# Image 0 in pairs of chunks: wider instructions, a third silu place in PSUM, a third stage buffer, sums of one part on TensorE and new orders on all engines

## The chip, the cores and the metric

The kernel runs on the 8 cores of one Trainium2 chip. The batch has 16 images, each core takes 2 of them, and the cores exchange nothing. The metric is the device time of the slowest core in microseconds (us).

## The reference, cut to what matters

Two layers on x of shape (16, 256, 128, 128), each a group normalization, a "convolution" and a residual sum:

```python
# layer 0
x = x + silu(scale * concat(haar_conv(gn(x)[:, :64]), gn(x)[:, 64:]) + shift)
# layer 1
x = x + einsum('oi,bihw->bohw', W, gn(x))
# gn: 32 groups of 8 channels, mean and variance over all pixels of an image
# haar_conv: 4 kinds of 16 channels; Haar forward, a 3x3 (or 1x3, 3x1) depthwise filter, Haar inverse
# W = softplus(P) * mask + 1e-3 * eye        (256 x 256)
```

Both normalizations need sums over a whole image before the next step can start: the statistics of x before any silu, those of x1 = x + silu(...) before any product of layer 1.

## The kernel before, in words

**Tiles.** An image (n = 0 or 1) is cut into chunks of 128 partitions x 1024 f32 (512 KB). Part A holds the 64 Haar channels (8 chunks, the image's upper half in partitions 0 to 63, the lower half, turned, in 64 to 127), part D the last 64 channels (8 chunks, in the same way), part C the 128 channels between (16 chunks). Chunks lie in slots of `xs_all` and `last_c`.

**Layer 0 of one image.** `bn` takes statistics of a chunk on VectorE (DVE), two instructions of 512 columns. Part D of image 0 is measured on ScalarE (ACT) instead, by `measure_d`, with one pass of Square and one of Identity per chunk, each summing as it goes (L606). `stats` turns sums into group means by a small matmul on TensorE (PE, L442), `scales` makes the affine factors from them. `haar` on DVE makes the Haar band of an A chunk in two steps, a vertical one (L840; some are made on GpSimd (POOL), by `vertical`, L685 and L687) and one across (L845). `conv` on PE is the 9-tap filter as 9 matmuls for two chunks (L436), `edges` corrects its rim on DVE (L872). Then `silu_a`, `silu_d`, `silu_c` on ACT (L581, L590), an addition to x (`add` on DVE, L885 and L891, or `copy` on POOL, a DMA that accumulates, L697), and a square with a running sum (ACT L612 or DVE L900). `stats2_ad` and `stats2_c` turn those into the second normalization, `weights_ad` and `weights_c` scale W's columns with it (`lhs`), with the residual's identity added in.

**Layer 1.** One output tile e (of 32 per image) is 128 output channels x 1024 pixels. It is the sum of `product_t` (parts A and D, L467) and `product_c` (part C, L475) in one of three PSUM buffers `mm0` to `mm2` (a ring), then `empty` (ACT L642 or DVE L1017) adds a bias and moves it into one of two buffers of `stage`, and `store` writes it to HBM. `result` in the tables means both products. Image 0's products are f32. For image 1, x1 and the weights are split into a high and a low fp32r part (`high`, ACT L633, `low`, DVE L995), and each product is three passes.

**What sets the order.** Nothing is scheduled when the kernel is built: each engine has a table (`ACT_ORDER`, `DVE_ORDER`, `PE_ORDER`, `POOL_ORDER`) that lists its steps one after another, and each step waits for semaphores of the steps it needs. SP's loads and stores are written in program order. An engine whose step waits holds everything behind it. The silu of an image 0 chunk goes to `mm0` or `mm1` if DVE adds it, else to one of three SBUF buffers (`silu_at`). Image 1's A loads start right behind image 0's; the last 19 loads of image 1 wait until products of image 0 are done and slots are free (`LOADS_AFTER`: after every fourth tile, three or four chunks).

Where the work of both images meets:

```python
for e in range(OUTS):
    store(0, e)
    if e % 4 == 2:
        sp.wait_ge(mm_done, e + 2)
        for part, q in LOADS_AFTER[e // 4]:
            load(part, 1, q)
```

Of the kernel before, what the change touches and what calls it, by code (L numbers as in the profile page):

```python
# [20 lines left out]
P = 128  # L21
# [12 lines left out]
STAGES = 2  # L34
# [4 lines left out]
PART_PIXELS = (PIXELS // 2, PIXELS // 2, PIXELS)  # L39

# [19 lines left out]
def slot_tables():  # L60
    a = [[q for q in range(POS)], [SPARE + q for q in range(POS)]]
    d = [[POS + q for q in range(POS)], None]
    c = [[2 * POS + k for k in range(PLACES)], None]
    freed = [s for q in range(POS) for s in (a[0][q], d[0][q], c[0][2 * q], c[0][2 * q + 1])]

    late = [(D, q) for q in range(AFTER_CONV, POS)] + [(C, k) for k in range(PLACES)]
    d[1] = [SPARE + POS + q for q in range(AFTER_CONV)] + freed[:POS - AFTER_CONV]
    c[1] = freed[POS - AFTER_CONV:len(late)]
    loads = [[] for _ in range(POS)]
    for i, chunk in enumerate(late):  # L70
        loads[i // 4].append(chunk)
    return a, d, c, loads


SLOT_A, SLOT_D, SLOT_C, LOADS_AFTER = slot_tables()


FIRST_LOADS = [(A, 0), (A, 1), (D, 0), (A, 2), (A, 3), (D, 1), (A, 4), (A, 5), (D, 2),
               (A, 6), (A, 7), (D, 3), (D, 4), (D, 5), (D, 6), (D, 7)]


def steps(text):
# [7 lines left out]
    measure_d0 1 0 2 3 4 5 7 6, silu_a0 0 1, exponentials0 0, silu_d0 0, silu_a0 2, silu_d0 6, square_a0 1 0,  # L90
    silu_a0 3, silu_d0 4, silu_a0 4, silu_d0 7, square_d0 4, square_a0 2 4, silu_a0 5 6, square_a0 3, silu_a0 7,
    silu_d0 5, square_d0 0 6, silu_d0 3, square_a0 6 5, silu_d0 2 1, square_d0 7, silu_c0 0 12 4, square_d0 1,
    silu_c0 15 10, square_d0 3, silu_c0 14, square_a0 7, silu_c0 6 8 13, square_c0 10, silu_c0 1 9, square_c0 8,
    silu_c0 3 5, square_c0 12, silu_c0 7, square_c0 13, silu_c0 2 11, square_c0 0 9 7 3 11, empty0 0 1 2 3 4 5,
    silu_a1 0 1 2 3 4 5, empty0 9 10, silu_d1 0, silu_a1 6, silu_d1 3, square_a1 1, silu_d1 5 1, empty0 12,
    silu_d1 4, square_d1 3, empty0 13 14, silu_a1 7, empty0 15, square_d1 5, silu_d1 6, empty0 16, square_a1 0,
    silu_d1 7 2, square_d1 0, empty0 17 18, square_d1 1 2, square_a1 7 2, square_d1 7, empty0 20, square_d1 6,
    square_a1 6 3, empty0 21, square_a1 4, silu_c1 0 8 6 1 3, empty0 23, silu_c1 12 14 11 13 7 15 2, square_c1
    1, high1 0, square_c1 13, high1 1, silu_c1 10, square_c1 14, silu_c1 5 4, square_c1 8 2, empty0 28,
    square_c1 7, silu_c1 9, square_c1 5 10 9, high1 2, empty0 30 31, high1 3, empty1 0, high1 4 5 6 7 8 9,  # L100
    empty1 5 6, high1 10 11, empty1 8, high1 12 13, empty1 9, high1 14 15 16 17, empty1 14, high1 18 19 20 21,
    empty1 17, high1 22 23, empty1 20, high1 24 25 26 27 28 29, empty1 25, high1 30, empty1 26, high1 31, empty1
    28
# [1030 lines left out]
```

## Time and profile before

| | us |
|---|---|
| median of 3 runs | 357.59 (357.35 to 360.14) |
| the profiled execution | 357.19 |
| its span, first to last instruction of the slowest core | 355.4 |
| spans of the 8 cores | 343.8 to 355.4 |

The span is cut into three stretches by what PE may do: up to about 124 us layer 0 of image 0, then its 32 tiles while layer 0 of image 1 runs on the other engines, and from about 254 us the 32 tiles of image 1. In the profile, times are us unless marked ns; PE, DVE, ACT, POOL and SP are the five engines; "[2.73 <-PE mm L436]" behind a row is the engine's idle time before it and what ended it. An f32 matmul stands as two records.

### The profile page before, as it was taken

Reading aid. Unit: us, or ns where it says so; the run is one execution under the profiler, and the core shown is the slowest. Engines: PE = TensorE matmul, PEld = TensorE weight load, DVE = VectorE, ACT = ScalarE, POOL = GpSimd, SP = SyncE. Lnnn points to the kernel's source line nnn. Section 1 sums busy time; section 2 is a strip of 40 time slices with the busy share of each in tenths; the row PEclk is TensorE's granted clock in tenths of the full one; section 3 lists DMA queues with packets and bytes.
Section 4 is the critical chain, followed back from the end, with each engine's and each line's share of the span. In section 5 each row is a group of like instructions: output and inputs, shape, how many; then the busy total and the mean of one; then the engine's idle time right before and its main releaser. Section 6 shows DMA issues by size and latency. Waiting matters only on the chain.

```text
span 355.4 us, 3687 instructions; the slowest of 8 cores (343.8 to 355.4 us)
## 1 busy us (share of the span) xinstructions
PE 295.3 (83%) x1148; PEld 153.6 (43%) x1148; DVE 283.2 (80%) x552; ACT 235.2 (66%) x364; POOL 24.3 (7%) x33
## 2 busy tenths in 40 slices
PE   0458686407989599999989849999799999999995
PEld 0223232103434244433433313344477777777773
DVE  5788699699999889897969768999967548575753
ACT  4269999799999233378969877899633653453440
POOL 2321000002321000000000000011000000000000
PEclk9996988957999999999999987999899999999999
DMA  7999999975999536788879772399524353544345
GB/s 181 326 331 325 343 317 346 311 234 97 194 194 183 178 118 181 278 226 308 236 256 290 238 276 80 146 249 209 215 105 174 146 236 125 231 179 177 143 180 209
DMA packets 22163, 77.95 MB, mean 219 GB/s; under 512 B 2432, under 2 KB 3456, under 8 KB 22144
## 3 DMA queue, kind: packets, MB, share of 16 engines
q1 hardware_dynamic: 19552, 68.28, 55.1%
q0 software_dynamic: 2592, 9.44, 14.1%
q8 instruction: 9, 0.15, 0.2%
q14 instruction: 10, 0.08, 0.1%
HBM read 34.58 MB, written 33.55 MB: 192 GB/s over the span
## 4 chain that ended last, share of the span: by engine, by line
PE 44%; DVE 25%; DMA 18%; issue 5%; ACT 4%; SPq 2%; DVEq 0%; ACTq 0%
PE mm L475 20%; PE mm L467 18%; DMA out_x<-stage 11%; DMA xs_all<-in_x 7%; PE mm L436 6%; DVE junk_dve L900 4%; DVE bnst L779 4%; DVE xs_all L891 3%; SPq L381 2%; DVE stage L1017 2%; DVE xs_all L885 2%; ACT stage L642 2%; DVE xs_all L840 2%; DVE small_values L733 1%; DVE xs_all L845 1%
## 5 line engine op out<-in xcount | busy, mean ns | idle before, releaser
L436 PE MATMUL mm<-xs_all,lhs 128*128 128x512 f32 x96 | 51.7, 696 | 21.1 <-DVE xs_all L845 15.5
L779 DVE BATCH_NORM_STATS2 bnst<-xs_all 128x6 f32<-128x512 f32 x100 | 62.1, 680 | 7.4 <-DMA xs_all<-in_x 7.4
L642 ACT ACTIVATE stage<-mm,small_values 128x1024 f32<-128x1024 f32 x32 | 35.3, 1108 | 44.7 <-DMA out_x<-stage 19.4
L467 PE MATMUL mm<-xs_all,lhs 64*128 64x512 f32 x256 | 61.8, 615 | 2.1 <-ACT stage L642 2.1
L633 ACT ACTIVATE parts<-xs_all 128x1024 fp32r<-128x1024 f32 x32 | 32.4, 1050 | 36.8 <-PE mm L467 36.7
L995 DVE TENSOR_TENSOR parts<-xs_all,parts 128x1024 fp32r<-128x1024 f32 x32 | 38.5, 1220 | 20.6 <-ACT parts L633 20.6
L1017 DVE TENSOR_SCALAR stage<-mm,small_values 128x1024 f32<-128x1024 f32 x32 | 40.8, 1281 | 13.3 <-PE mm L475 6.3
L467 PE MATMUL mm<-parts 64*128 64x512 f32 x384 | 50.4, 409 | 0.0
L475 PE MATMUL mm<-parts 128*128 128x512 f32 x192 | 48.5, 401 | 0.0
L612 ACT ACTIVATE junk<-xs_all 128x1024 fp8e4<-128x1024 f32 x42 | 44.1, 1050 | 3.5 <-DVE xs_all L891 1.5
L590 ACT ACTIVATE silu<-xs_all,small_values 128x1024 f32<-128x1024 f32 x34 | 41.8, 1231 | 5.5 <-DVE small_values L827 2.8
L467 PEld LDWEIGHTS mm<-parts 64*128 64x128 f32 x384 | 35.8, 190 | 13.5 <-issue 4.9
L436 PEld LDWEIGHTS mm<-xs_all,lhs 128*128 128x128 f32 x96 | 21.0, 225 | 47.6 <-issue 25.6
L475 PEld LDWEIGHTS mm<-parts 128*128 128x128 f32 x192 | 34.8, 188 | 12.4 <-issue 4.9
L467 PEld LDWEIGHTS mm<-xs_all,lhs 64*128 64x128 f32 x256 | 23.3, 190 | 37.0 <-issue 33.2
L475 PE MATMUL mm<-xs_all,lhs 128*128 128x512 f32 x80 | 37.2, 606 | 1.2 <-DVE lhs L983 1.2
L697 POOL DMA_DIRECT2D xs_all<-silu x15 | 13.1, 876 | 193.8 <-ACT silu L590 193.8
L606 ACT ACTIVATE junk<-xs_all 128x1024 fp8e4<-128x1024 f32 x16 | 16.9, 1057 | 12.7 <-DMA xs_all<-in_x 11.9
L475 PE MATMUL mm<-last_c,lhs 128*128 128x512 f32 x48 | 24.2, 647 | 0.0
L475 PEld LDWEIGHTS mm<-xs_all,lhs 128*128 128x128 f32 x80 | 14.3, 189 | 22.7 <-issue 20.7
L442 PE MATMUL scratch<-small_values,cn 128*128 128x2 f32 x12 | 2.8, 303 | 25.3 <-DVE small_values L800 23.4
L891 DVE TENSOR_TENSOR xs_all<-xs_all,silu 128x1024 f32<-128x1024 f32 x19 | 22.5, 1218 | 1.7 <-ACT silu L590 1.6
(118 smaller groups left out, 283.6 us busy)
## 6 DMA issues: line engine op xcount, KB each, us to landing
out_x<-stage SPq DMA_DIRECT2D x64, 512.0 KB, 2.8
xs_all<-in_x SPq DMA_DIRECT2D x58, 512.0 KB, 12.6
xs_all<-silu POOLq DMA_DIRECT2D x15, 512.0 KB, 5.3
last_c<-in_x SPq DMA_DIRECT2D x6, 512.0 KB, 19.3
last_c<-silu POOLq DMA_DIRECT2D x3, 512.0 KB, 6.0
stage<-in_P_t SPq DMA_DIRECT2D x1, 256.0 KB, 19.4
stage<-in_mask_t SPq DMA_DIRECT2D x1, 256.0 KB, 16.7
stage<-in_eye_t SPq DMA_DIRECT2D x1, 256.0 KB, 16.2
```

What stands on the lines that cost most here:

```text
L436: last = pe.matmul(conv_bank(pb), tap_matrix(tap), cpad[:, pb * BROWS + dy:pb * BROWS + dy + BROWS, dx:dx + QW], start=tap == 0, stop=tap ...
L467: last = pe.matmul(buffer[:, a * HALF:(a + 1) * HALF], lhs_of[lanes, 1 + i, m * P:(m + 1) * P], chunk[lanes, :], start=first and i == 0, s ...
L475: last = pe.matmul(buffer[:, a * HALF:(a + 1) * HALF], lhs_of[:, 0, m * P:(m + 1) * P], chunk, start=first, stop=last_of_unit)
L590: act.activation(silu_unit(name, n, q), chunk_of(part, n, q), ACT.Silu, scale=pas_s[:, n, part:part + 1], bias=pas_b[:, n, part:part + 1], ...
L606: act.activation(junk[:, :], chunk_of(D, n, q), function, saturate=False, accum_out=d_sums[:, k, q:q + 1]).then_inc(d_measured, 1)
L612: act.activation(junk[:, :], at_slot(slot), ACT.Square, saturate=False, accum_out=squares[:, n, column:column + 1]).then_inc(squared_act, 1)
L633: act.activation(in_two(high_tile(j)), halves(LAST, j)[0], ACT.Identity).then_inc(high_ready, 1)
L642: act.activation(stage[:, at % STAGES, :], mm[at % RING][:, :], ACT.Identity, bias=bias[:, n, e % 2:e % 2 + 1]).then_inc(emptied_act, 1)
L779: last = dve.bn_stats(bnst[:, bn_at[part] + 2 * q + h, :], chunk_of(part, n, q)[:, h * HALF:(h + 1) * HALF])
L891: dve.tensor_tensor(x1, x1, silu_unit(name, n, k), ALU.add).then_inc(added_dve, 1)
L995: dve.tensor_tensor(in_two(low_tile(j)), halves(LAST, j)[0], in_two(high_tile(j)), ALU.subtract) \
L1017: dve.tensor_scalar(stage[:, at % STAGES, :], mm[at % RING][:, :], bias[:, n, e % 2:e % 2 + 1], None, ALU.add) \
```

## The change

For image 0 silu, add, copy and square take two neighbouring chunks in one instruction of 2048 columns (`GRAIN = (2, 1)`, `tile_of`), and `silu_a` a whole conv block of 512 columns four times. These wide silus have three places: the first two silu buffers, both `stage` buffers, and `mm0` with `mm1` (`silu_places`). DVE's squares write their product back over the silu's place, so that `junk_dve` goes. Part D of image 0 is measured by Square alone on ACT, and its plain sums are made on PE, by a matmul with the averaging matrix into one PSUM bank, summed over all chunks (`sums`), which `stats` then reduces on DVE. After the first four tiles a third stage buffer is used, the slot of image 0's first A chunk; so each late load comes one place later against `mm_done`. SP gets an order table of its own, and all tables are new; 13 vertical Haar steps stand on POOL (4 before), products of layer 1 stand in groups instead of one tile after the other. Accumulating copies are five wide ones of image 0 (thirteen narrow before) and six narrow ones of image 1 (five before).

```diff
-STAGES = 2
+STAGES, MORE_STAGES = 2, 1
+GRAIN = (2, 1)
+SILU_UNITS = 3
...
 POOL_ORDER = steps("""
-    vertical0 0 1 4 6, copy_d0 7 5 2, copy_c0 0 4 15 14 6 13 9 3 7 2, copy_c1 7 2 10 5 4
+    vertical0 0 2 4 5 6 7, vertical1 0, copy_d0 3, vertical1 1 2 3 4 5, copy_c0 3 4, vertical1 6, copy_c0 5 2,
+    copy_c1 7 2 6 12 3 11
 """)
...
+def silu_places():
+
+    places, last_use = {}, {"psum": -3, 0: -2, 1: -1}
+    for at, step in enumerate(SILUS):
+        if step[1] == LAST:
+            places[step] = [t for t in SILUS if t[1] == LAST].index(step) % SILU_UNITS
+            continue
+        allowed = ("psum", 0, 1) if added_by_dve(step) else (0, 1)
+        places[step] = min(allowed, key=lambda place: last_use[place])
+        last_use[places[step]] = at
+    return places
...
         def silu_unit(*step):
-            space, r = silu_at(step)
-            return silu[:, r, :] if space == "sbuf" else mm[r][:, :]
+            place = PLACE_OF[step]
+            if step[1] == LAST:
+                return silu[:, place, :]
+            if place == "psum":
+                return mm_all[:, 0:2 * CHUNK]
+            return (stage if place else silu)[:, 0:2, :].rearrange("p a w -> p (a w)")
...
+        def stage_of(at):
+
+            return at % STAGES if at < 2 * STAGES else (at - 2 * STAGES) % (STAGES + MORE_STAGES)
...
+        def stage_buffer(at):
+            b = stage_of(at)
+            return stage[:, b, :] if b < STAGES else at_slot(STAGE_SLOTS[b - STAGES])
...
+                if n and part == D and EARLY_D <= q < AFTER_CONV:
+
+                    sp.wait_ge(conv_done, IMAGES * PAIRS)
+                elif n and (part, q) in LATE:
+
+                    sp.wait_ge(mm_done, (LATE.index((part, q)) + MORE_STAGES) // 4 * 4 + 4)
...
+            def sums(part, q):
+
+                of = SUMS["adc"[part]]
+                pe.wait_ge(x_in[0][part][q], 16)
+                for h in range(2):
+                    last = pe.matmul(sums_bank(part), grp_half, chunk_of(part, 0, q)[:, h * HALF:(h + 1) * HALF],
+                                     start=(of[0][2], 0) == (q, h), stop=(of[-1][2], 1) == (q, h))
+                if of[-1][2] == q:
+                    last.then_inc(summed["adc"[part]], 1)
...
-            def measure_d(n, q):
-
-                act.wait_ge(x_in[n][D][q], 16)
-                for k, function in enumerate((ACT.Square, ACT.Identity)):
-                    wait_junk()
-                    act.activation(junk[:, :], chunk_of(D, n, q), function, saturate=False,
-                                   accum_out=d_sums[:, k, q:q + 1]).then_inc(d_measured, 1)
-                    junk_writes.append(d_measured)
...
+                    dve.tensor_reduce(rest[:, 1:2], columns[:, 0:len(of)], AX.X, ALU.add)
+                    small(dve.tensor_reduce(rest[:, 0:1], sums_bank(part), AX.X, ALU.add))
...
-                dve.scalar_tensor_tensor(out=junk_dve[:, :], in0=x1, scalar=1.0, in1=x1, op0=ALU.mult, op1=ALU.mult,
-                                         saturate=False, accum_out=squares[:, n, column:column + 1]).then_inc(squared_dve, 1)
+                x1, column, name = tile_of(part, n, k), (0, POS, 2 * POS)[part] + k, "silu_" + "adc"[part]
+                wait_added(dve, (name, n, k))
+                dve.scalar_tensor_tensor(out=silu_unit(name, n, k), in0=x1, scalar=1.0, in1=x1, op0=ALU.mult, op1=ALU.mult,
+                                         accum_out=squares[:, n, column:column + 1]).then_inc(squared_dve, 1)
```

How the orders move, at three places. First TensorE at the start of the program, before: the four conv blocks of image 0 (into `mm`) with the small statistics matmuls (into `scratch`) between.

```order
L436 MATMUL mm<-xs_all,lhs 128x512 x6
L436 MATMUL mm<-xs_all,u 128x512 x3
L442 MATMUL scratch<-small_values,cn 128x2
L436 MATMUL mm<-xs_all,lhs 128x512 x6
L436 MATMUL mm<-xs_all,u 128x512 x3
L442 MATMUL scratch<-small_values,cn 128x2
L436 MATMUL mm<-xs_all,lhs 128x512 x6
L436 MATMUL mm<-xs_all,u 128x512 x3
```

The same place now; `bias_scratch<-xs_all,cn` are the sums of part D.

```order
L512 MATMUL mm<-xs_all,lhs 128x512 x6
L512 MATMUL mm<-xs_all,u 128x512 x3
L492 MATMUL bias_scratch<-xs_all,cn 128x512 x2
L518 MATMUL scratch<-small_values,cn 128x2
L512 MATMUL mm<-xs_all,lhs 128x512 x6
L512 MATMUL mm<-xs_all,u 128x512 x3
L492 MATMUL bias_scratch<-xs_all,cn 128x512 x14
L518 MATMUL scratch<-small_values,cn 128x2
L512 MATMUL mm<-xs_all,lhs 128x512 x6
L512 MATMUL mm<-xs_all,u 128x512 x3
```

Sixteen matmuls of 512 columns came in, fourteen of them between the second conv block and part D's statistics, with the third conv block behind them.

Second VectorE just ahead of the statistics of image 0's part C (`BN_AGGR`), before; `xs_all<-xs_all,cn 128x512` is a vertical Haar step that DVE makes itself, `128x4x64` the step across.

```order
L779 BN_STATS bnst<-xs_all 128x6 x2
L840 SCALAR_TENSOR_TENSOR xs_all<-xs_all,cn 128x512
L845 SCALAR_TENSOR_TENSOR xs_all<-xs_all,cn 128x4x64
L779 BN_STATS bnst<-xs_all 128x6 x2
L885 SCALAR_TENSOR_TENSOR xs_all,x1_sums<-mm0,xs_all 128x1024
L779 BN_STATS bnst<-last_c 128x6 x2
L885 SCALAR_TENSOR_TENSOR xs_all,x1_sums<-mm1,xs_all 128x1024
L779 BN_STATS bnst<-xs_all 128x6 x2
L779 BN_STATS bnst<-last_c 128x6 x4
L840 SCALAR_TENSOR_TENSOR xs_all<-xs_all,cn 128x512
L845 SCALAR_TENSOR_TENSOR xs_all<-xs_all,cn 128x4x64
L799 BN_AGGR small_values<-bnst 128x2
```

And now.

```order
L865 BN_STATS bnst<-xs_all 128x6 x2
L984 TENSOR_TENSOR xs_all<-xs_all,silu 128x2048
L865 BN_STATS bnst<-last_c 128x6 x2
L865 BN_STATS bnst<-xs_all 128x6 x2
L938 SCALAR_TENSOR_TENSOR xs_all<-xs_all,cn 128x4x64
L938 SCALAR_TENSOR_TENSOR xs_all<-silu,cn 128x4x64
L865 BN_STATS bnst<-xs_all 128x6 x2
L865 BN_STATS bnst<-last_c 128x6 x4
L965 TENSOR_TENSOR mm<-mm,small_values 128x8x2
L877 BN_AGGR small_values<-bnst 128x2
```

The vertical steps left DVE here, and additions stand in pairs of chunks.

Third TensorE around image 0's second statistics of part C (L452, now L528), before: one tile's product of A and D ahead, one behind, then the first product of part C.

```order
L436 MATMUL mm2<-xs_all,u 128x512 x3
L467 MATMUL mm0<-xs_all,lhs 128x512 x4
L452 MATMUL scratch<-small_values,cn 128x2
L467 MATMUL mm1<-xs_all,lhs 128x512 x4
L475 MATMUL mm0<-xs_all,lhs 128x512 x2
L458 MATMUL bias_scratch<-small_values,wt 128x1 x6
```

And now.

```order
L512 MATMUL mm<-xs_all,u 128x512 x3
L543 MATMUL mm<-xs_all,lhs 128x512 x8
L528 MATMUL scratch<-small_values,cn 128x2
L543 MATMUL mm<-xs_all,lhs 128x512 x4
L534 MATMUL bias_scratch<-small_values,wt 128x1 x6
L551 MATMUL mm<-xs_all,lhs 128x512 x8
```

Three tiles' products of A and D and the bias sums now stand ahead of the first product of part C, which is followed by three more of part C.

## Rows read from the trace of the kernel before

**Rows 1.** The page's head and part 1: busy us (share of span), instructions.

```profile
span 355.4 us, 3687 instructions; the slowest of 8 cores (343.8 to 355.4 us)
...
PE 295.3 (83%) x1148; PEld 153.6 (43%) x1148; DVE 283.2 (80%) x552; ACT 235.2 (66%) x364; POOL 24.3 (7%) x33
```

**Rows 2.** Windows: us, busy of PE, PEld, DVE, ACT, POOL; granted clock, DMA share, GB/s.

```profile
40.00:60.00 20.00, 13.44 (x25) 5.71 (x26) 19.21 (x44) 19.22 (x34) 0.00 (x0) 0.85 1.00 334
...
280.00:300.00 20.00, 20.00 (x125) 14.57 (x122) 13.22 (x12) 9.98 (x10) 0.00 (x0) 1.00 0.42 166
```

**Rows 3.** Timeline of DVE: start, us, instruction, count, [idle before <-releaser].

```profile
39.10 0.18 DVE L872 TENSOR_TENSOR mm<-mm,small_values 128x16 f32<-128x16 f32 x1 [2.73 <-PE mm L436]
...
66.36 0.18 DVE L872 TENSOR_TENSOR mm<-mm,small_values 128x16 f32<-128x16 f32 x1 [2.69 <-PE mm L436]
...
78.22 1.02 DVE L799 BATCH_NORM_AGGREGATE small_values<-bnst 128x2 f32<-128x192 f32 x1
...
119.75 0.17 DVE L917 TENSOR_REDUCE small_values<-silu_sums 128x1 f32<-128x16 f32 x1
```

**Rows 4.** Groups by line: count, busy us, mean ns, idle before.

```profile
L779 DVE BATCH_NORM_STATS2 bnst<-xs_all 128x6 f32<-128x512 f32 x100 | 62.1, 680 | 7.4 <-DMA xs_all<-in_x 7.4
...
L590 ACT ACTIVATE silu<-xs_all,small_values 128x1024 f32<-128x1024 f32 x34 | 41.8, 1231 | 5.5 <-DVE small_values L827 2.8 <-DVE xs_all L891 2.3 <-DVE xs_all L885 0.4
...
L891 DVE TENSOR_TENSOR xs_all<-xs_all,silu 128x1024 f32<-128x1024 f32 x19 | 22.5, 1218 | 1.7 <-ACT silu L590 1.6
...
L900 DVE SCALAR_TENSOR_TENSOR junk_dve<-xs_all 128x1024 fp8e4<-128x1024 f32 x16 | 19.5, 1222 | 0.8
L606 ACT ACTIVATE junk<-xs_all 128x1024 fp8e4<-128x1024 f32 x16 | 16.9, 1057 | 12.7 <-DMA xs_all<-in_x 11.9
```

**Rows 5.** Timeline of PE, in the columns of rows 3.

```profile
28.64 7.84 PE L436 MATMUL mm<-xs_all,lhs 128*128 128x512 f32 x12
...
108.15 5.31 PE L436 MATMUL mm<-xs_all,lhs 128*128 128x512 f32 x12
...
123.89 1.98 PE L475 MATMUL mm<-xs_all,lhs 128*128 128x512 f32 x4 [1.15 <-DVE lhs L983]
125.72 1.40 PE L458 MATMUL bias_scratch<-small_values,wt 128*128 128x1 f32 x12
...
181.68 1.99 PE L467 MATMUL mm<-xs_all,lhs 64*128 64x512 f32 x8 [1.05 <-ACT stage L642]
...
197.48 1.99 PE L467 MATMUL mm<-xs_all,lhs 64*128 64x512 f32 x8 [1.01 <-ACT stage L642]
...
211.77 0.59 PE L442 MATMUL scratch<-small_values,cn 128*128 128x2 f32 x2 [5.04 <-DVE small_values L800]
...
254.34 0.38 PE L452 MATMUL scratch<-small_values,cn 128*128 128x2 f32 x2 [2.51 <-DVE small_values L924]
```

**Rows 6.** Timeline of DVE, two vertical Haar steps of the same shape.

```profile
18.57 1.52 DVE L840 SCALAR_TENSOR_TENSOR u<-xs_all,cn 128x512 f32<-128x512 f32 x1
...
28.22 0.75 DVE L840 SCALAR_TENSOR_TENSOR u<-xs_all,cn 128x512 f32<-128x512 f32 x1
```

**Rows 7.** Timeline of POOL: the second instruction of one vertical Haar step.

```profile
18.26 1.27 POOL L687 TENSOR_TENSOR xs_all<-xs_all 128x512 f32<-128x512 f32 x1
```

**Rows 8.** The chain of waits in order of time: start, us, what.

```profile
200.43 8.66 DMA xs_all<-in_x
...
266.33 2.97 PE mm L467 x24
269.30 2.97 PE mm L475 x12
...
351.03 1.28 DVE stage L1017
```

**Rows 9.** The page's part 6: issues, KB each, median us to landing.

```profile
xs_all<-in_x SPq DMA_DIRECT2D x58, 512.0 KB, 12.6
xs_all<-silu POOLq DMA_DIRECT2D x15, 512.0 KB, 5.3
```

More of the change, by code:

```diff
@@ L64, in slot_tables @@
     freed = [s for q in range(POS) for s in (a[0][q], d[0][q], c[0][2 * q], c[0][2 * q + 1])]
[L66 to L79, printed above, removed]
+    late = [(D, q) for q in reversed(range(AFTER_CONV, POS))] + [(C, k) for k in range(PLACES)]
+    left = freed[MORE_STAGES:]
+    d[1] = [SPARE + POS + q for q in range(AFTER_CONV)] + left[:POS - AFTER_CONV][::-1]
+    c[1] = left[POS - AFTER_CONV:len(late)]
+    return a, d, c, late, freed[:MORE_STAGES]
+SLOT_A, SLOT_D, SLOT_C, LATE, STAGE_SLOTS = slot_tables()
 def steps(text):
@@ L156, in added_by_dve, with shares, units @@
     return (silu[0].replace("silu", "add"), *silu[1:]) in ADDS_DVE
+def silu_places():
[8 more added lines that the diff above has]
+    return places
+PLACE_OF = silu_places()
+def shares(one, other):
+    def units(step):
+        place = PLACE_OF[step]
+        return {place} if step[1] == LAST else {0: {0, 1}, 1: {"stage"}, "psum": {"psum"}}[place]
+    return bool(units(one) & units(other))
 def through(order, *step):
@@ L359, in wait_added, with wait_free @@
                 engine.wait_ge(added_dve, through(ADDS_DVE, *add))
+        def wait_free(engine, step):
+            square = (step[0].replace("silu", "square"), *step[1:])
+            if square in SQUARES_DVE:
+                engine.wait_ge(squared_dve, through(SQUARES_DVE, *square))
+            else:
+                wait_added(engine, step)
         def wait_emptied(engine, n, e):
@@ L414, in _, with swap @@
-            for e in range(OUTS):
-                store(1, e)
-            for r in range(STAGES):
-                sp.wait_ge(stored[r], 16 * len(range(r, IMAGES * OUTS, STAGES)))
+                sp.dma_start(out[n, e], stage_buffer(at)).then_inc(stored[stage_of(at)], 16)
+            def swap():
+                sp.wait_ge(weights_made, 1)
+                sp.dma_start(wt[high, 1, :], wt[low, 1, :]).then_inc(weights_swapped, 16)
+                sp.dma_start(wt[low, 2, :], wt[high, 2, :]).then_inc(weights_swapped, 16)
@@ L580, in silu_a @@
                         k = 2 * a + b
-                        last = act.activation(pixels[:, a, b, :, :], pair[:, QROWS * (q % 2):QROWS * (q % 2 + 1), :],
-                                              ACT.Silu, scale=acts[:, n, k:k + 1], bias=acts[:, n, 4:5])
+                        last = act.activation(pixels[:, a, b, :, :], rows, ACT.Silu, scale=acts[:, n, k:k + 1],
+                                              bias=acts[:, n, 4:5])
                 last.then_inc(silu_done, 1)
```

314 lines of the change are left out of this document (171 added, 143 removed).

## The prediction

> **What bounds the kernel now.** I read the page first: PE is busy 83% of the span, DVE 80%, ACT 66% [rows 1]. No engine fills the span, so I went to the windows. Between 40 and 60 us DVE and ACT are both busy 19.2 of 20 while PE has 13.4; between 280 and 300 PE is busy all 20 and DVE 13.2 [rows 2]. The bound moves: two engines make layer 0 of image 0, PE makes layer 1, and the joints between them are waits. The timelines of DVE and PE give those. DVE reaches the statistics of image 0's part C at 78.22 and the second ones, after the last square, at 119.75 [rows 3], 41.5 us later. PE starts the first product of part C at 123.89 [rows 5]. From there it stops for a bank twice (1.05 and 1.01), for image 1's C statistics (5.04) and for image 1's second C statistics at 254.34 (2.51) [rows 5]. Last, the chain of waits: from the third tile of image 1 on it is PE alone, 2.97 per group of 24 records of A and D and 2.97 per group of 12 of C, without a gap, until DVE empties the last bank at 351.03 [rows 8]. Two groups make two tiles, so a tile costs 2.97, and 32 of them 95 us. The change leaves that work as it is. So what it can give lies ahead of 123.89 (layer 0 of image 0) and in PE's stops.
>
> **Up to the C statistics of image 0 (DVE at 78.22).** What leaves DVE: four vertical Haar steps (two of image 0, two of image 1) go to POOL, 4 x 0.75 [rows 6] = 3.0. Ten additions of a chunk (1.218 each [rows 4], 12.2) become five of a pair. A pair is not in the trace. The slope from 512 columns (0.75, rows 6) to 1024 (1.218, rows 4) is 0.47 per 512, so 2048 columns take 1.218 + 0.94 = 2.15; the bounds are 1.22 (no cost by columns) and 2.44 (two single ones). Five pairs: 10.8, a gain of 1.4. DVE waits for the second conv block (2.73) and the fourth (2.69) [rows 3]. The first stays, since that block starts on the same statistics as before. The second goes, as more part C statistics now stand ahead of it: -2.7.
> What comes: part D's sums. PE makes 14 matmuls between the second conv block, which ends at about 39.1 [rows 3], and D's statistics. A matmul is two records. Twelve records take 5.31 right behind other work and 7.84 after an idle stretch [rows 5], so 14 matmuls take 12.4 to 18.3 and end at 51.5 to 57.4. Behind the edge of that conv block DVE has three chunks of statistics (six times 0.68, 4.1), two additions of pairs (4.3) and `made_weights`, brought forward from the next stretch; without that last one it is there at 39.1 + 8.4 = 47.5, with it near 50. I take the low end, as PE is already running, plus a reduction of 512 columns: +1.5, at most +7.5. The 16 matmuls replace 8 passes of 1.06 on ACT [rows 4]. That shortens ACT's start by 8.5 but DVE is what sets this stretch, so it is counted at nothing. `made_weights` is moved from the next stretch into this one and left out of both sums. Sum of this part: -3.0 - 1.4 - 2.7 + 1.5 = **-5.6**.
>
> **From there to the second C statistics (41.5 us).** Five of six vertical steps go to POOL: -3.75. Nine additions of a chunk (11.0) become six of a pair (12.9), because fewer parts are added by DMA: +1.9. Nine squares (1.222 each [rows 4], 11.0) become three pairs (6.5): -4.5. Statistics of three chunks of image 1 are brought forward, six instructions of 0.68 [rows 4]: +4.1. One copy of a conv block comes in, about as long as one of those: +0.7. Two waits are new: a square for an accumulating copy of a pair, and the weights for a small matmul that now stands behind the third conv block of image 1. A copy of one chunk lands in 5.3 [rows 9]; a pair takes between 5.3 and 10.6 by twice that row, and stands some 8 us ahead of its square, so 0 to 3 us; together with the matmul I take +1.5.
> POOL's steps have a price of their own. A DVE step of 128x512 took 0.75, and the same took 1.52 when it started at 18.57 [rows 6] while POOL's two-operand step ran from 18.26 to 19.53 [rows 7]: 0.77 lost. Nine more vertical steps stand on POOL, seven of them, image 1's, among DVE's additions and scale factors. Bounds: nothing, if POOL runs beside statistics only, and 9 x 1.27 = 11.4 if each holds DVE for its whole second instruction. I take four such hits, +3.0, nearest to the one row.
> The Trainium skill bears on this: "SBUF — State Buffer", section "Who interferes with whom", says that a DVE instruction with two SBUF inputs contends with a GpSimd instruction that reads SBUF, and that the later of the two blocks altogether. The trace agrees in that one pair of rows. By that rule the wide additions, whose silu now lies in SBUF more often than in PSUM, would also hold POOL up; without it this part would come out 3 us lower.
> ACT in this stretch: eight silus of a pair (1.231 + 0.9 and the reading of the sum, some 2.2) and eight squares of a pair (some 2.1) make 34 us, so it would end at about 112 if it starts at the scale factors near 78. DVE stays the later one by a few us, and the narrower gain of ACT is cover, not sum. Sum of this part: -3.75 + 1.9 - 4.5 + 4.1 + 0.7 + 1.5 + 3.0 = **+2.95**.
>
> **PE at that joint.** Before, two tiles' products of A and D were ready when part C began, and the bias sums (1.40) came behind. Now three stand ahead, and the bias sums too, in time in which PE waited. A tile's product of A and D, eight records, takes 1.99 [rows 5]: -2.0 - 1.4 = **-3.4**.
>
> **Layer 1 of image 0 and the joint to image 1.** PE's two stops for a bank come from `stage`, whose stores are late. With three buffers they go: **-2.1**. What is late next is image 1's last C loads. They wait for 20 finished tiles, as before, and the last one landed 8.66 after its issue [rows 8]; but one more load waits for that point, so +0.524 MB in the same burst; at the 334 GB/s of the fullest window [rows 2] that is **+1.6**. From there DVE is full until PE's stop at 254.34. In this stretch it has one addition (1.22) and one square (1.22 and a small read) less: **-2.5**. The stop itself stays. The 32 tiles of image 1 keep their 2.97 each. Their new order puts three products of one kind together, so that a bank is at some ten places needed 2.97 after its tile is done (two half products of 1.49), not 5.94. Emptying needs 1.28 [rows 8]; I take **+1.0** for that (0 to 12, below).
>
> **The sum.** -5.6 + 2.95 - 3.4 - 2.1 + 1.6 - 2.5 + 1.0 = -8.05. The profiled execution took 357.2 with a span of 355.4; it lies 0.4 under the median of 357.6. 357.2 - 8.05 = **349.1 us**. The unknown terms alone (sums 0 to +6 beyond what I took, POOL's steps, the waits, the banks within a few us) carry it from 344 to 354.5.
>
> **The rivals.**
> *Everything fits (343.6).* POOL's steps hide behind statistics, the copies land in time, no bank is late: the +3.0, the +1.5 and the +1.0 go, 349.1 - 5.5 = 343.6. For it: statistics, which read one operand, are DVE's largest group [rows 4]. Against: image 1's vertical steps stand among additions.
> *The gain is given back at image 1's loads (357).* Tiles are done sooner, but loads, stores and the wide copies share the DMA queues, which are fully busy from 40 to 60 [rows 2]. If the last C loads land in 12.6 as the median load did [rows 9], and not 8.66, that is +3.9 at the joint, and as much again if part D's seven loads of image 1, which now wait for the conv blocks or for tiles, hold PE at the second statistics: 349.1 + 7.8 = 356.9. For it: the 5.04 stop is already one on loads. Against: this part of the trace is less busy than the first.
> *Slower: the banks (361.1).* In the last stretch each of ten places needs its bank 2.97 after the tile is done. An emptying of 1.28 that stands behind a `low` (1.2, as an addition of that shape [rows 4]) and a wait for a store leaves nothing. If each such place costs 1.2, that is 12, and 349.1 + 12 = 361.1. It decides once a place loses more than 0.8 (8.05 over ten). For it: no slack is left if one step is ahead. Against: DVE is busy 13.2 and ACT 10.0 of 20 there [rows 2].
> That the sums on PE come at the high end (+6) is within the range.
>
> **How the numbers follow.** A measurement of this kernel tells about 1%, 3.6 us, so faster is below 354. Likeliest 0.5 (own range 344 to 354.5), everything fits 0.2, given back 0.17, banks 0.13. Faster: 0.46 of the first, 0.2, and 0.06 of the third: 0.72. Slower: 0.11 of the fourth and 0.02 of the third: 0.13. The rest is 0.15. The range reaches from 341, a little under the second case, to 359, between the third and the fourth.
>
> **What would show it.** Right: DVE's `BN_AGGR` of part C near 72.6 plus the time of `made_weights`, now ahead of it, not 78.2; PE's first C product near 121; no PE stop for a bank in image 0; PE's stop at image 1's second C statistics near 246; then tiles at 2.97. Wrong: D's statistics on DVE after 55; a DVE step of two operands that takes twice its usual time at more than four places; PE gaps in the last stretch; a C load that lands later than 10 us after its issue.

## The result, and the profile after

The changed kernel takes 343.1 us (median of 4 runs, 342.9 to 344.5), the kernel before 357.5 in the same comparison: a ratio of 0.960, 95% interval 0.956 to 0.9635, so 14.4 us faster where 8.05 were forecast. Medians here leave out the few executions in which the cores of one die showed a lower granted clock and took longer. The profiled execution took 344.45, the longest of the four, with a span of 342.6; the span of before is 355.4 [rows 1], so the traces account for 12.8 of the 14.4.

The page's head and part 1 of the changed kernel, beside [rows 1]: DVE lost 19 us of work and 49 instructions; POOL has 15 us more work, PE 6.

```profile
span 342.6 us, 3618 instructions; the slowest of 8 cores (333.8 to 342.6 us)
...
PE 301.4 (88%) x1180; PEld 159.9 (47%) x1180; DVE 264.0 (77%) x503; ACT 227.5 (66%) x300; POOL 38.9 (11%) x44
```

The windows that answer to [rows 2], in the same columns. PE now fills 18.9 of 20 us between 40 and 60, at a granted clock of 1.00 and not 0.85, since it makes part D's sums there. ACT has some room (16.0, was 19.2).

```profile
40.00:60.00 20.00, 18.88 (x46) 8.28 (x45) 19.44 (x36) 16.03 (x21) 1.96 (x2) 1.00 0.99 325
280.00:300.00 20.00, 20.00 (x128) 15.64 (x126) 11.65 (x10) 11.65 (x12) 0.00 (x0) 1.00 0.47 188
```

The timeline of DVE, beside [rows 3]. The wait for the second conv block is 0.62, was 2.73; that for the fourth is gone. The C statistics (`L877`) come at 72.53, were 78.22; the second ones (`L1007`) at 114.59, were 119.75. Two small steps (`L817`, part of the scale factors) take five times their usual 0.22; one wait of 1.94 is new.

```profile
36.51 0.18 DVE L965 TENSOR_TENSOR mm<-mm,small_values 128x16 f32<-128x16 f32 x1 [0.62 <-PE mm L512]
...
51.47 0.22 DVE L817 SCALAR_TENSOR_TENSOR small_values<-small_values 128x1 f32<-128x1 f32 x1
...
52.69 1.13 DVE L817 SCALAR_TENSOR_TENSOR small_values<-small_values 128x1 f32<-128x1 f32 x1
...
72.53 1.02 DVE L877 BATCH_NORM_AGGREGATE small_values<-bnst 128x2 f32<-128x192 f32 x1
...
75.31 1.16 DVE L817 SCALAR_TENSOR_TENSOR small_values<-small_values 128x1 f32<-128x1 f32 x1
...
80.41 0.91 DVE L938 SCALAR_TENSOR_TENSOR xs_all<-xs_all,cn 128x256 f32<-128x256 f32 x1
...
103.45 0.16 DVE L1034 TENSOR_SCALAR small_values<-scratch 128x2 f32<-128x2 f32 x1 [1.94 <-PE scratch L523]
...
114.59 0.15 DVE L1007 TENSOR_REDUCE small_values<-silu_sums 128x1 f32<-128x8 f32 x1
```

The timeline of PE, beside [rows 5]. Twelve records of the second conv block take 5.40, were 7.84. The 28 last records of the sums end at 48.5. The first product of part C starts at 119.65, was 123.89. Where two stops for a bank stood in image 0 there are one of 2.07 and, at 235.66, a short one of 0.56; the one for image 1's C statistics is 2.17, was 5.04; that for its second ones stands at 244.00, was at 254.34.

```profile
28.25 0.38 PE L518 MATMUL scratch<-small_values,cn 128*128 128x2 f32 x2 [0.92 <-DVE small_values L878]
28.50 5.40 PE L512 MATMUL mm<-xs_all,lhs 128*128 128x512 f32 x12
...
36.31 12.18 PE L492 MATMUL bias_scratch<-xs_all,cn 128*128 128x512 f32 x28
...
118.29 1.50 PE L534 MATMUL bias_scratch<-small_values,wt 128*128 128x1 f32 x12 [0.44 <-DVE small_values L1068]
119.65 7.11 PE L551 MATMUL mm<-xs_all,lhs 128*128 128x512 f32 x16
...
141.36 2.64 PE L551 MATMUL mm<-xs_all,lhs 128*128 128x512 f32 x4 [2.07 <-DVE stage L1106]
...
203.39 0.38 PE L518 MATMUL scratch<-small_values,cn 128*128 128x2 f32 x2 [2.17 <-DVE small_values L878]
...
244.00 0.38 PE L528 MATMUL scratch<-small_values,cn 128*128 128x2 f32 x2 [3.01 <-DVE small_values L1014]
```

The chain of waits in order of time, beside [rows 8]. At 130.16 a store takes 9.76 to land and the bank stop hangs on it; at 190.61 image 1's last C loads take 8.87; at 235.01 an accumulating copy stands ahead of the last squares. From 256 on the chain is PE alone again, now in longer groups: 48 and 24 records make four tiles in 11.44, 2.86 a tile, where it was 2.97.

```profile
130.16 9.76 DMA out_x<-stage
...
190.61 8.87 DMA xs_all<-in_x
...
235.01 5.98 DMA xs_all<-silu
...
256.18 5.75 PE mm L543 x48
261.93 5.69 PE mm L551 x24
```

Set side by side by landmarks (start of the row named, us of the profiled span; the forecast's terms sorted to the same borders, `made_weights`, 2.55 by its three rows, moved from the second stretch into the first):

| Stretch | before | after | measured | forecast |
|---|---|---|---|---|
| to the C statistics of image 0 | 78.22 | 72.53 | -5.7 | -3.0 |
| to its second C statistics | 41.53 | 42.06 | +0.5 | +0.4 |
| to image 1's C statistics (joint, layer 1) | 92.02 | 88.80 | -3.2 | -3.9 |
| to image 1's second C statistics | 42.57 | 40.61 | -2.0 | -2.5 |
| to the end | 101.06 | 98.60 | -2.5 | +1.0 |

The three in the middle are within 0.7. The first and the last are each some 3 us better than forecast. One agreement is partly chance: in a second trace of the same kernel (the mark, below) the five are -5.3, -1.1, -3.2, -2.8 and -2.3, as the wait of 1.94 in the second stretch is 0.31 there. The experiments ask why.

### The profile page after: what moved, and what is told of

Same layout as the page of the kernel before. It is cut to its first block, busy times and chain, and to the rows that moved or that the text cites. A ratio compares the mean times of both kernels' runs of the same rounds, so it can differ in the third digit from the quotient of the medians.

```text
span 342.6 us, 3618 instructions; the slowest of 8 cores (333.8 to 342.6 us)
## 1 busy us (share of the span) xinstructions
PE 301.4 (88%) x1180; PEld 159.9 (47%) x1180; DVE 264.0 (77%) x503; ACT 227.5 (66%) x300; POOL 38.9 (11%) x44
## 4 chain that ended last, share of the span: by engine, by line
PE 56%; DVE 20%; DMA 13%; issue 5%; ACT 2%; POOL 1%; SPq 1%; ACTq 0%; DVEq 0%; POOLq 0%
PE mm L551 23%; PE mm L543 22%; DVE bnst L865 7%; DMA xs_all<-in_x 5%; PE mm L512 5%; DMA xs_all<-silu 5%; PE bias_scratch L492 4%; DMA out_x<-stage 3%; DVE xs_all L984 2%; DVE small_values L817 2%; ACT silu L678 2%; DVE xs_all L938 1%; DVE silu L990 1%; SPq L457 1%; PE bias_scratch L534 1%
## 5 line engine op out<-in xcount | busy, mean ns | idle before, releaser
L512 PE MATMUL mm<-xs_all,lhs 128*128 128x512 f32 x96 | 48.3, 658 | 17.6 <-DVE xs_all L938 17.6
L731 ACT ACTIVATE stage<-mm,small_values 128x1024 f32<-128x1024 f32 x26 | 28.8, 1108 | 32.7 <-PE mm L551 24.5
L702 ACT ACTIVATE junk<-xs_all 128x1024 fp8e4<-128x1024 f32 (+1 forms) x37 | 49.1, 1326 | 1.9 <-DVE xs_all L984 0.7
L551 PE MATMUL mm<-parts 128*128 128x512 f32 x192 | 46.5, 396 | 0.0
L551 PE MATMUL mm<-xs_all,lhs 128*128 128x512 f32 x80 | 36.8, 610 | 2.1 <-DVE stage L1106 2.1
L1106 DVE TENSOR_SCALAR stage<-mm,small_values 128x1024 f32<-128x1024 f32 x18 | 23.1, 1283 | 18.4 <-PE mm L543 8.8
L678 ACT ACTIVATE silu<-xs_all,small_values 128x1024 f32<-128x1024 f32 (+1 forms) x26 | 33.7, 1296 | 3.5 <-DVE small_values L920 1.1
L731 ACT ACTIVATE xs_all<-mm,small_values 128x1024 f32<-128x1024 f32 x16 | 17.7, 1109 | 21.3 <-PE mm L551 13.7
L984 DVE TENSOR_TENSOR xs_all<-xs_all,silu 128x1024 f32<-128x1024 f32 (+1 forms) x19 | 24.0, 1277 | 3.7 <-ACT silu L678 3.7
L512 PE MATMUL mm<-xs_all,u 128*128 128x512 f32 x48 | 21.9, 592 | 0.0
L694 ACT ACTIVATE junk<-xs_all 128x1024 fp8e4<-128x1024 f32 x8 | 8.4, 1056 | 19.9 <-DMA xs_all<-in_x 19.4
```

What stands on the lines that cost most here:

```text
L512: last = pe.matmul(conv_bank(pb), tap_matrix(tap), cpad[:, pb * BROWS + dy:pb * BROWS + dy + BROWS, dx:dx + QW], start=tap == 0, stop=tap ...
L551: last = pe.matmul(buffer[:, a * HALF:(a + 1) * HALF], lhs_of[:, 0, m * P:(m + 1) * P], chunk, start=first, stop=last_of_unit)
L678: act.activation(silu_unit(name, n, q), tile_of(part, n, q), ACT.Silu, scale=pas_s[:, n, part:part + 1], bias=pas_b[:, n, part:part + 1], ...
L702: act.activation(junk[:, 0:GRAIN[n] * CHUNK], x1, ACT.Square, saturate=False, accum_out=squares[:, n, column:column + 1]).then_inc(squared ...
L731: act.activation(stage_buffer(at), mm[at % RING][:, :], ACT.Identity, bias=bias[:, n, e % 2:e % 2 + 1]).then_inc(emptied_act, 1)
L984: dve.tensor_tensor(x1, x1, silu_unit(name, n, k), ALU.add).then_inc(added_dve, 1)
```

## The experiments

Each kernel is the changed one with the edit shown; `-` and `+` are pieces of the order tables. Times are medians, beside 343.0 for the changed kernel (the mark). The mark, the store first, the old order of image 1 and the late sums ran together; the others ran in two more groups of four, without the changed kernel beside them.

**The mark.** No edit.

> The changed kernel once more, unaltered, as the mark that the three runs beside it are held against. Both theories: 0.960 of the kernel before (0.956 to 0.964).

343.0 us (341.5 to 344.65), ratio 0.953 (0.948 to 0.959). The interval overlaps with that of the first comparison; the kernel before was slower in this group (360.4), the changed one the same.

**The store first.**

```diff
-store0 0 1, load_d1 7 5 6, store0 2 3 4 5
+store0 0 1, store0 2, load_d1 7 5 6, store0 3 4 5
```

> One place in the order of SP: the store of image 0's third tile is issued ahead of three loads of image 1's part D, which wait for four finished tiles, and not behind them. Theory (the stop of 2.07 us at 141 is that store waiting behind these loads): the store is issued near 127 instead of 130, the stop goes and the slow matmuls behind it too, 2 to 3.4 us less in all. Rival (the stop is the slowness of the store itself, 9.76 us from issue to landing): the stop stays at 1 us or more and the time within 1 us of the changed kernel's.

342.9 us: no difference, and with a stop of 1.18 left the signs are the rival's. The trace says more. The store is issued at 125.34, the stop is 1.18 where the mark has 1.89, and the records behind it ran at full pace; PE reached image 1's C statistics 2.3 us sooner than in the mark. It gave that back at the next joints. What is left of the stop hangs on DVE, which empties that bank behind statistics that wait 2.90 for a load. The timeline of PE in this run:

```profile
139.12 1.99 PE L551 MATMUL mm<-xs_all,lhs 128*128 128x512 f32 x4 [1.18 <-DVE stage L1106]
...
199.86 0.59 PE L518 MATMUL scratch<-small_values,cn 128*128 128x2 f32 x2 [2.40 <-DVE small_values L878]
...
241.24 0.59 PE L528 MATMUL scratch<-small_values,cn 128*128 128x2 f32 x2 [3.75 <-DVE small_values L1014]
```

In the mark these stand at 202.15 and 241.88 (stop 2.11). DVE's timeline says what held it: one of the last three squares waits for a copy.

```profile
238.25 1.23 DVE L990 SCALAR_TENSOR_TENSOR silu<-xs_all 128x1024 f32<-128x1024 f32 x1 [2.06 <-DMA xs_all<-silu]
```

**The silu of that copy earlier**, with the store first.

```diff
-silu_c1 3, square_c1 7, high1 1, silu_c1 11, empty0 28
+silu_c1 3 11, square_c1 7, high1 1, empty0 28
```

> The store of image 0's third tile ahead of three loads again, and with it the silu of image 1's part C place 11, the last one that is added by DMA, two places earlier on ACT. Theory (with the store early TensorE reaches image 1's statistics 2.3 us sooner, and what ate that gain is DVE's wait of 2.06 for that one accumulating copy): the copy lands 2 us sooner, DVE's wait is under 0.5, TensorE's stop at the second C statistics of image 1 is 2 or less where it was 3.75, in all 1.5 to 2.5 us under the changed kernel, 341. Rival (copies in this stretch land when the queues let them, and the gain goes elsewhere): within 0.7 us.

340.8 us (339.5 to 343.2, 6 runs), ratio 0.949 (0.945 to 0.953). DVE's wait for the copy is 0.14 (236.27 to 236.41), PE's stop 1.64, its matmul of the second C statistics starts at 239.40. The size is the one expected and the trace shows the step that gave it. It is the lowest median of the study, 2.2 under the changed kernel; by times alone the two are not apart, as the intervals of their ratios overlap.

**Image 1 one tile after the other.**

```diff
-product_t1 4 5 6, product_c1 4 5 6, result1 7, product_t1 8 9, product_c1 8 9 10 11, ...
+result1 4 5 6 7 8 9 10 11 12 ...
```

> Image 1's products in the old order, one tile after the other, so that matmuls over 64 rows and over 128 rows change places once for each tile (some 32 times) and not 18 times. Theory (a change from one kind of matmul to the other costs about 0.13 us on TensorE, and the grouped order saves 14 of them): a group of 24 and a group of 12 take 2.97 each again, and the last stretch is 1.8 us longer, in all +1 to +2.5. Rival (the grouping gives nothing, the higher granted clock of these runs does it): tiles stay at 2.87, the time within 0.7 us. Rival by the prediction (the grouping costs banks): 1 us less.

345.9 us, +2.9. The tiles cost 2.97 again, groups of 24 and 12 in turn, at a granted clock of 1.00 (from 255 to 338), so the rival of the clock falls; the changed kernel's longer groups cost less for each. Timeline of PE, the old order first, then the changed kernel's:

```profile
261.25 3.04 PE L540 MATMUL mm<-parts 64*128 64x512 f32 x24
264.22 3.04 PE L548 MATMUL mm<-parts 128*128 128x512 f32 x12
267.19 3.04 PE L540 MATMUL mm<-parts 64*128 64x512 f32 x24
```

```profile
277.70 7.30 PE L543 MATMUL mm<-parts 64*128 64x512 f32 x60
284.93 5.74 PE L551 MATMUL mm<-parts 128*128 128x512 f32 x24
290.61 4.40 PE L543 MATMUL mm<-parts 64*128 64x512 f32 x36
```

A group of 60 starts 7.23 ahead of the next, one of 24 takes 2.97: 36 records more cost 4.26, so 24 would cost 2.84, and 0.13 of the 2.97 belongs to the change of kind. The groups over 128 rows give more: 24 records take 5.68 (284.93 to 290.61) and 12 take 2.97, so 12 records more cost 2.71, and 0.26 of the 2.97 belongs to the change. The mean of the two is 0.195. The old order changes kind 30 times in image 1, the new one 17 times: 13 x 0.195 = 2.5, where the theory had 1.8. By the traces the last stretch is 3.5 longer than the mark's (97.3 and 93.8); 0.9 of that is a lower clock behind the second C statistics (24 records in 5.49, where the mark took 4.61).

The Trainium skill ("TensorEngine Tiling (Array Packing)", section "Tiling Modes") says that a change of the tiling mode, not of the tile alone, drains TensorE. These rows agree: `64*128` and `128*128` are two modes, and a change cost 0.13 us on the groups of the one and 0.26 on those of the other.

**Two stage buffers**, the third slot idle.

```diff
-return at % STAGES if at < 2 * STAGES else (at - 2 * STAGES) % (STAGES + MORE_STAGES)
+return at % STAGES
```

> Only two stage buffers are used, the third slot lies idle; loads, orders and all else stay. Theory (the grouped order finishes up to four tiles 1.43 apart, and two buffers cannot take them): TensorE stops for banks in the last stretch, which is 3 us or more longer, and in image 0; 4 us or more in all. Rival, as predicted (the third buffer is worth the 2.1 of image 0's bank stops): 0 to 2 us, with the last stretch as it is.

352.8 us, +9.8: the theory's side, but twice its size and mostly at another place. Besides the stop near 140, PE stops six times for a bank (0.84, 0.66, 2.30, 0.65, 2.74, 0.36) where the changed kernel has one such stop of 0.56, and twice for a tile's low part (0.32, 1.02). The largest, in its timeline:

```profile
171.77 3.53 PE L543 MATMUL mm<-xs_all,lhs 64*128 64x512 f32 x8 [2.30 <-ACT stage L731]
...
240.08 3.51 PE L543 MATMUL mm<-xs_all,lhs 64*128 64x512 f32 x8 [2.74 <-ACT stage L731]
...
320.42 2.96 PE L551 MATMUL mm<-parts 128*128 128x512 f32 x12 [1.02 <-DVE parts L1085]
```

The eight records behind each of the first two take 3.5, not 1.99, so these stops cost 1.5 more than themselves (not every stop does: behind one of 1.95 in the run with the earlier silu eight records took 1.99). The last stretch, from 249.41 to 345.57, is 2.4 longer than the changed kernel's 93.8, a little under the 3 expected; the rest lies ahead of it. So the grouped orders of both images need the third buffer.

**Part D's sums all behind the second conv block.**

```diff
-conv0 0, sums_d0 1, stats0 0, conv0 1, sums_d0 2 5 7 4 3 0 6
+conv0 0, stats0 0, conv0 1, sums_d0 1 2 5 7 4 3 0 6
```

> The first two matmuls of part D's sums are moved from ahead of the second conv block to behind it; nothing else. Theory (these matmuls keep TensorE from standing idle ahead of the block, and so the granted clock does not fall): the twelve records of that block take 7.8 us again, not 5.4, DVE waits 2.5 to 3.2 for it, not 0.6, and the whole is 2 to 3 us longer. Rival (the block is fast for another reason, as its inputs are there earlier): 5.4 us stays, the time within 0.7 us.

345.4 us, +2.4, as expected, but by another way: my theory fell. The conv block still takes 5.40, behind 1.65 of idle time. The loss comes from part D's statistics, which DVE reaches at 50.71 and not 48.59, after a wait of 1.86, since 32 records now stand there in a row.

**The first conv block early**, with the sums late and then as in the change.

```diff
-load_a0 0 3 1 2
+load_a0 0 1 2 3
-haar0 0, bn_a0 2, haar0 1 2, bn_a0 3
+haar0 0 1 2, bn_a0 2 3
```

> Image 0's first loads and Haar steps in the old sequence, so that the first conv block starts near 13.6 and not near 16, and all of part D's sums behind the second conv block. Theory (the clock falls behind an idle stretch of some 5 us, and the changed kernel has none only as its first conv block runs later): TensorE stands idle 4 us or more ahead of A's statistics, the twelve records of the second block take 7 to 8 us, DVE waits for it 2 us or more, and the whole is 2 to 4 us over the run with the sums late alone (345.4). Rival (something else in the changed kernel keeps it fast): 5.4 us with that idle stretch too.

> The same early first conv block, with the first two matmuls of part D's sums ahead of the second block as in the changed kernel. Theory (they break the idle stretch): the second block takes 5.4 to 6.5 us although the first one ended 2 us or more earlier, and the whole is within 1 us of the changed kernel's 343.0. Rival (four short records don't hold the clock): 7 us or more, DVE waits 2 us or more, 2 us longer.

345.9 and 342.6 us. PE's timeline of the first, then of the second:

```profile
14.05 7.38 PE L512 MATMUL mm<-xs_all,lhs 128*128 128x512 f32 x12 [14.05 <-DVE xs_all L938]
...
27.36 0.38 PE L518 MATMUL scratch<-small_values,cn 128*128 128x2 f32 x2 [3.34 <-DVE small_values L878]
27.60 7.09 PE L512 MATMUL mm<-xs_all,lhs 128*128 128x512 f32 x12
```

```profile
25.62 1.98 PE L492 MATMUL bias_scratch<-xs_all,cn 128*128 128x512 f32 x4 [1.22 <-DMA xs_all<-in_x]
28.05 0.38 PE L518 MATMUL scratch<-small_values,cn 128*128 128x2 f32 x2 [0.44 <-DVE small_values L878]
28.29 5.40 PE L512 MATMUL mm<-xs_all,lhs 128*128 128x512 f32 x12
```

With the early block the idle time ahead of the second one is 3.34, the granted clock from 28.6 to 36 is 0.79, and DVE waits 2.33. With four records of sums put into it, the block takes 5.40 and DVE waits 0.64. The theory's mechanism holds, with an idle stretch of 3.34 where 4 or more was expected; its price doesn't: 0.5 us over the run with the sums late alone, not 2 to 4, since the statistics themselves came 1.3 sooner (27.36, was 28.65).

**The sums on ACT.**

```diff
 def measure(part, q):
+    act.activation(junk[:, 0:CHUNK], chunk_of(part, 0, q), ACT.Identity, saturate=False,
+                   accum_out=measured[:, column - POS:column - POS + 1])
-conv0 0, sums_d0 1, stats0 0, conv0 1, sums_d0 2 5 7 4 3 0 6
+conv0 0, stats0 0, conv0 1
```

> Part D's sums of image 0 go back to ACT, one more pass of 1.24 us a chunk, and TensorE makes none. Theory (ACT is busy from 33 us on without a gap up to part D's scale factors, so these passes push D's statistics back): D's statistics come near 54 instead of 48.6, and the whole is 3 to 6 us longer, which is what the sums on TensorE are worth. Rival, as predicted (ACT's relief counts for nothing and TensorE's sums cost 1.5): 1.5 us shorter.

347.3 us, +4.3. DVE reaches part D's statistics at 55.45, after a wait of 6.83 for ACT; in the changed kernel it is 48.59. The second conv block takes 5.40 here too, behind 2.49 of idle time and without a sum on PE. From 40 to 60 PE stands mostly idle there, at a granted clock of 0.52, but DVE waits for none of its blocks in that stretch, so the loss is ACT's.

**Pairs as two instructions.**

```diff
-act.activation(silu_unit(name, n, q), tile_of(part, n, q), ACT.Silu, ...)
+for h in range(GRAIN[n]):
+    own = slice(h * CHUNK, (h + 1) * CHUNK)
+    act.activation(silu_unit(name, n, q)[:, own], tile_of(part, n, q)[:, own], ACT.Silu, ...)
```

(likewise for the squares, the additions and part A's silu)

> Each instruction of ACT and DVE on a pair of chunks of image 0 (silu, square, addition) becomes two of one chunk each with the old shapes; places, copies and orders stay. Theory (the pairs are worth most on ACT, which in this kernel has no slack left behind part C's scale factors): by the rows a silu of a pair saves 0.58 there, a square 0.38 and a silu of part A 1.5, so 9.5 us come back between the C statistics and ACT's last square, now at 112; the second C statistics come 5 us or more after 114.6 and the whole is 4 to 10 us longer. Rival, as predicted (DVE sets that stretch and ACT is cover): only DVE's 14 instructions count, 0.15 each, +1 to +2.5.

347.1 us, +4.1. ACT's last square ends at 116.1, not 111.8, and DVE waits for it:

```profile
116.20 0.17 DVE L1032 TENSOR_REDUCE small_values<-squares 128x1 f32<-128x16 f32 x1 [0.99 <-ACT junk L709]
```

ACT lost 4.3 there, not 9.5: narrow silus start 1.22 apart, so a pair saves 2 x 1.22 - 2.08 = 0.36 and not 0.58; the reading of one sum lies beside the next instruction. That used up a cover that was there: in the changed kernel ACT ends 3.0 ahead of DVE's reading of the squares (1.3 in the mark). The reading comes 1.3 later than in the changed kernel's trace and 2.6 later than in the mark's (113.57), not 5 or more; of the 2.6 DVE's own narrower instructions make 1.6, as it would have read at 115.2, and the wait for ACT 1.0. So both theories have a share. The rest of the 4.1 falls behind it: PE's stop at these statistics is 1.95 and not 0.39, the eight records behind it take 3.68 and not 1.99, and the bank stop is 2.63. Whether silus, squares or additions make that part was not tested.

**Image 1's vertical steps on DVE.**

```diff
-vertical0 0 2 4 5 6 7, vertical1 0, copy_d0 3, vertical1 1 2 3 4 5, copy_c0 3 4, vertical1 6, copy_c0 5 2
+vertical0 0 2 4 5 6 7, copy_d0 3, copy_c0 3 4 5 2
```

> The seven vertical Haar steps of image 1 that POOL makes go back to DVE; those of image 0 stay. Theory (DVE's hits by POOL are real but smaller than the work saved): DVE gets 7 x 0.75 = 5.25 of work back and loses some 3 us of hits (an `L817` of 1.13 and one of 1.16 where 0.22 is usual, an `L938` of 0.91 where 0.48 is, a wait of 0.52), so the second C statistics come about 2 us later and the whole is 1 to 3 us longer. Rival (no hits, as in the case that everything fits): 5 us longer. Rival (hits as dear as the work): within 0.7 us.

346.9 us, with a wide spread (343.9 to 347.9), +3.9. The profiled execution is the fastest of the four. In it DVE needs 24.95 us from the C statistics to the second A and D statistics, was 23.36: five vertical steps (3.75) came in and 2.2 us of hits went out. So the hits are priced. The changed kernel's trace makes the second C statistics only 0.6 later here (115.19, was 114.59), but that is its wait of 1.94 for a small matmul, which is 0.34 here. Against the mark's trace, where that wait is 0.31 with the steps on POOL, they come 1.9 later (113.31), about the 2 that the theory gave. What the slower executions lose further on was not recorded and stays open.

**More of the same**, on top of the run with the silu earlier.

```diff
-add_a1 0, edges1 3, bn_d1 5, add_a1 1, empty0 4
+add_a1 0, edges1 3, add_a1 1, bn_d1 5, empty0 4
-high1 2, empty0 30 31, high1 3
+empty0 30 31, high1 2 3
```

> On top of the early store and the early silu: DVE's second addition of image 1's part A goes ahead of the statistics that wait 2.75 us for a load, and ACT empties image 0's last two banks ahead of a copy to `parts` that waits for a square. Theory (DVE's chain of image 1 sets the joint, so what goes into its waits counts): TensorE's stop of 1.03 near 140 goes, the one of 0.62 behind the second C statistics goes, DVE is 1.2 us ahead from 140 on, and the whole is 1 to 2 us under the 340.8 of the run with the store and the silu alone. Rival (image 1's late loads or copies take it back as they took the early store): within 0.7 us of 340.8.

342.9 us, 2.2 more than without. The first edit did its part: the stop near 140 is gone. The second harmed: the low part of a tile now waits 1.88 for its high part, PE stops 1.04, and the bias sums (2.72, were 1.50) and the next 24 records (7.19, were 5.73) run slowly behind it.

Five parts of the change were taken out one at a time (pairs, sums on PE, third buffer, image 1's vertical steps on POOL, grouped products). They cost 4.1, 4.3, 9.8, 3.9 and 2.9, together 25.0, more than the 14.4 that the whole change gave. So a price found in this way holds for a part within the new orders; it is not the part's share of the gain.

## Why the forecast was right in direction and short in size

- **To the C statistics.** The first conv wait "stays" was the step that failed. A's statistics did come at the same time (28.25, was 28.20), but the first conv block starts later, at 15.67 and not 13.64, as its loads and Haar steps come in another sequence, and four records of sums follow it. The idle time ahead of the second block was 0.92 and no longer 5.16 [rows 5]. The runs show that either is enough: with the late block alone 5.40 (behind 1.65 of idle time), with the sums alone 5.40 (0.44), with neither 7.09 (3.34). In the trace it gave 2.1 us. The sums, taken at their low end of +1.5, came lower still: they ended at 48.5, not 51.5, as the second block ended near 36.3 and not 39.1, so DVE did not wait for them and paid only the reduction, 0.68. Against that stand 1.2 of hits by POOL, which the forecast had put into the next stretch alone.
- **ACT's relief "counted at nothing"** was wrong up to part D's statistics: with the sums on ACT, DVE waits 6.83 there, and the whole is 4.3 longer. The trace of before, where both engines were busy 19.2 of 20 [rows 2], gave a hint of it. In the next stretch the forecast was right: ACT "would end at about 112" and ended at 111.8, with DVE the later one by 1.3 to 3.0; the narrow pairs cost more than that cover.
- **To the second C statistics**, +0.4 against +0.5. The hits by POOL were about 3.4 us in all, 2.2 in this stretch and 1.2 in the one before (0.91 of it the `L817` at 52.69); +3.0 was taken. The +1.5 for two waits was met by luck: the one for the copy did not come, and the one for the matmul is 1.94 in this trace and 0.31 in the mark's. It depends on the clock that the conv block ahead of that matmul was granted: twelve records took 7.08 here and 5.39 in the mark, and the granted clock from 80 to 100 was 0.91 and 1.00. This is PE's timeline of that block, here and in the run with image 1's vertical steps on DVE:

```profile
93.63 7.08 PE L512 MATMUL mm<-xs_all,lhs 128*128 128x512 f32 x12 [1.93 <-DVE xs_all L938]
```

```profile
95.93 5.39 PE L512 MATMUL mm<-xs_all,lhs 128*128 128x512 f32 x12 [2.18 <-DVE xs_all L938]
```

The longer idle time went with the faster block, so the idle time right ahead of a block does not settle its pace by itself. Two more DVE steps were hit ahead of 40 us (1.51 at 13.14 where 0.74 is usual, 1.33 at 22.02 where 0.48 is), with the `L817` steps at 51.92 (0.54), 52.69 and 75.31 that makes five, so the forecast's sign of being wrong, more than four places, did come; A's statistics are no later for the first two. POOL is held up in its turn: its first step, usually 0.69, takes 2.56 while DVE adds a pair from two operands in SBUF (78.20 to 80.48). This is POOL's timeline:

```profile
78.48 2.56 POOL L769 TENSOR_SCALAR silu<-xs_all,cn 128x512 f32<-128x512 f32 x1 [2.03 <-DVE xs_all L938]
```

The Trainium skill ("SBUF — State Buffer", section "Who interferes with whom") says that issue order decides which of the two engines blocks. The trace agrees, now in both directions: the step ends at 81.04, 0.56 behind the addition. Copies of 1024 KB landed in 7.0, inside the 5.3 to 10.6 taken.
- **Joint and layer 1.** The bank stops did not all go. Of the 2.07 left (1.89 in the mark) some 0.7 is a store that stands on SP behind three loads which wait for four tiles; with the store first 1.18 or less remains, and that is DVE, held by a load ahead of the emptying. With an addition moved into that wait the stop is gone (the last run). That the store alone gave no time shows that PE is not the bound up to 244: DVE's chain of image 1, with a wait of 2.06 for a copy, took it back.
- **The last stretch.** The order was priced at +1.0 for late banks; it gave 2.5 (93.8 from the joint's product to PE's last one, 96.3 before), about what 13 changes of kind fewer are worth. "The 32 tiles keep their 2.97" was wrong by 0.1 a tile, and with three buffers no bank was late. The rival of the banks is refuted for this kernel; the run with two buffers, 352.8, shows that it was a real threat.
- **The other rivals.** The gain was not given back at image 1's loads: the last C loads landed in 8.87, not 12.6, and the stop there shrank from 5.04 to 2.17. "Everything fits" at 343.6 names the measured time, though its reasons failed: the hits are there. It is the two mis-sized terms, the first conv wait and the last stretch, that make up for them.

## What to carry to other kernels

Before costing an edit at nothing because an engine has cover, look whether a second engine is as busy in that stretch; here two were. An idle stretch of PE can be a cost of its own: the records behind it may run at the low clock, so that a stop of 2.30 cost 3.8, while one of 1.95 cost hardly more than itself. Two traces of one kernel differ by such luck, so compare an experiment with more than one of them. When a stop is removed and the time stays, follow the landmarks to the next wait; here it was one copy, whose silu stood two steps too late on ACT.

## What was not expected of the hardware

A change between matmuls of `64*128` and `128*128` costs 0.13 us on the groups of the first and 0.26 on those of the second, which no row of before had set apart. Twelve records of the second conv block take 5.40 at the granted clock of 1.00 and 7.1 to 7.8 behind an idle stretch of 3.34 or 5.16, and four records of 0.47 each in that stretch kept it at 1.00; elsewhere 1.93 of idle time went with 7.08 and 2.18 with 5.39. On ACT the reading of an accumulated sum (0.19) adds nothing where another activation follows: narrow silus start 1.22 apart with it.
